# An f32 key table, an earlier mask turn and later register loads in a cross-attention and expert kernel

## The edit

`rowkey` becomes f32: 3072 elements per partition as before, in twice the bytes of the same arena; GpSimd's memset and iotas write it and VectorE's compare reads it in that type, and `pick` stays bf16. On TensorE the turn of the first mask goes between the two halves of the first keys, ahead of the small matmul for the shift, and VectorE copies the turned mask before it computes `shift_col`. TensorE's register loads of `n` and `partial` move from before the first keys and the branch to just ahead of the loop.

```diff
-        rowkey = arenaB[:, 1:4, :].rearrange("p a b -> p (a b)")[:, 0:1536].bitcast(BF16)
+        rowkey = arenaB[:, 1:4, :].rearrange("p a b -> p (a b)")
...
+            dve.wait_ge(s["mt"], 2)
+            nc.vector.tensor_copy(maskT[:, 0, :], maskT_ps).then_inc(s["mc"], 1)
             dve.wait_ge(s["bd_row"], 1)
             dve.wait_ge(s["rowkey"], len(COMBOS) + 4)
             nc.vector.tensor_tensor(shift_col[:, :], bank[:, 3, 64:65], shift_rows[:, :], ALU.mult).then_inc(s["bias"], 1)
-            dve.wait_ge(s["mt"], 2)
-            nc.vector.tensor_copy(maskT[:, 0, :], maskT_ps).then_inc(s["mc"], 1)
...
-            n = pe.value_load(plan[0:1, 64:65], min_val=1, max_val=T)
             pe.wait_ge(s["kch"], 4)
             pe.wait_ge(s["pick"], 1)
             pe.sem_inc(s["mt"], 1)
             first_keys(0, 4)
+            mask_turn(0)
             pe.wait_ge(s["bd"], 9)
             mm(bank[:, 3, 64:65], ones[0:1, 0:P], bound[0:1, 3:4], start=True, stop=True).then_inc(s["bd_row"], 1)
             first_keys(4, G)
-            mask_turn(0)
             pe.wait_ge(s["gen_ready"], 1)
-            partial = pe.value_load(plan[0:1, 66:67], min_val=0, max_val=T)
             general = pe.value_load(plan[0:1, 65:66], min_val=0, max_val=1)
...
+            n = pe.value_load(plan[0:1, 64:65], min_val=1, max_val=T)
+            partial = pe.value_load(plan[0:1, 66:67], min_val=0, max_val=T)
             with pe.If(partial):
                 with pe.Fori(0, partial) as i:
                     tile_steps(i, True)
```

## The computation

```python
def xattn(query, ctx, mask, Wq, bq, Wk, bk, Wv, bv, Wo, bo):
    q, k, v = heads(query @ Wq.T + bq), heads(ctx @ Wk.T + bk), heads(ctx @ Wv.T + bv)
    scores = einsum('bhqd,bhkd->bhqk', q, k) / sqrt(8)
    scores = where(mask, finfo.min, scores)          # True hides a key
    return merge(softmax(scores) @ v) @ Wo.T + bo

x = x + xattn(layernorm(x), ctx, mask, ...)          # x (1, 1024, 128), ctx (1, 6404, 128)
n = layernorm(x)
probs, idx = top_k(softmax(n @ gate_w.T), 2)         # 8 experts, 128 -> 512 -> 128
x = x + sum_k probs[k] * (gelu(n @ w1[idx[k]] + b1[idx[k]]) @ w2[idx[k]] + b2[idx[k]])
```

## Baseline

| | before |
|---|---|
| measured time | 331.22 us (331.13 to 331.49) |
| profiled execution, its own time | 331.22 us |
| its span | 329.5 us |
| PE busy | 258.2 us (78%) |
| ACT busy | 231.5 us (70%) |
| DVE busy | 172.0 us (52%) |
| POOL busy | 78.6 us (24%) |
| mean granted clock of TensorE | 0.93 of full speed |

### Profiler output for the unedited kernel

How to read it: one execution, slowest core, us unless ns; L and a number is a source line. 1 busy time by engine, 2 the same in 40 slices (tenths; PEclk the granted TensorE clock), 3 DMA queues, 4 the chain that set the end, 5 groups by cost and what they waited for, 6 DMA issues and landing times.

```text
span 329.5 us, 6252 instructions
## 1 busy us (share of the span) xinstructions
PE 258.2 (78%) x1856; PEld 125.8 (38%) x1856; DVE 172.0 (52%) x422; ACT 231.5 (70%) x365; POOL 78.6 (24%) x134
## 2 busy tenths in 40 slices
PE   2689858599999998989999999985474079999940
PEld 2455535212212121212222222234463079898940
DVE  4798952235453535354535454448751327676622
ACT  4348674489999999999999999961794025555520
POOL 8892002000100100000101000402057604444430
PEclk9999995789999999999999999999898569999995
DMA  7999680010101010101001010199301171101114
GB/s 201 371 400 402 204 172 2 17 29 2 40 0 39 12 28 12 28 12 27 21 19 26 14 32 8 40 374 270 54 33 49 49 186 34 33 26 33 34 35 187
DMA packets 28931, 29.29 MB, mean 89 GB/s; under 512 B 15262, under 2 KB 22834, under 8 KB 28785
## 3 DMA queue, kind: packets, MB, share of 16 engines
q1 hardware_dynamic: 27456, 26.21, 26.3%
q0 software_dynamic: 1456, 2.86, 2.8%
HBM read 21.62 MB, written 7.45 MB: 88 GB/s over the span
## 4 chain that ended last, share of the span: by engine, by line
issue 29%; PE 25%; ACT 16%; DVE 12%; POOL 5%; SPq 5%; DMA 4%; DVEq 2%; ACTq 1%; POOLq 0%
ACT w2T L996 8%; ACT arenaB L996 8%; PE bank L1282 7%; PE bank L1401 5%; PE bank L1264 5%; SPq L318 4%; PE bank L1409 3%; POOL qS L380 2%; DVE arenaC L528 2%; DVE arenaB L899 2%; SPq L290 1%; PE bank L1170 1%; DMA x_sb<-in_x_dram 1%; DMA arenaA<-ys_dram 1%; DVE arenaB L905 1%
## 5 line engine op out<-in xcount | busy, mean ns | idle before, releaser
L716 DVE TENSOR_TENSOR arenaA<-bank,arenaA 128x512 f32<-128x512 f32 x80 | 55.2, 690 | 81.7 <-PE bank L1282 81.7
L996 ACT ACTIVATE arenaB<-bank 128x1024 f32<-128x1024 f32 x80 | 77.5, 1022 | 7.6 <-PE bank L1264 5.6
L996 ACT ACTIVATE w2T<-bank 128x1024 f32<-128x1024 f32 x80 | 76.7, 1028 | 2.9 <-PE bank L1264 1.6
L1264 PE MATMUL bank<-qS,keys 64*128 64x512 bf16 x324 | 63.7, 395 | 13.0 <-ACT w2T L996 5.7
L1264 PEld LDWEIGHTS bank<-qS,keys 64*128 64x128 bf16 x324 | 15.3, 93 | 101.3 <-ACT w2T L996 50.1
L1026 ACT ACTIVATE mask_u<-bank,arenaB 128x128 f32<-128x128 f32 x92 | 26.3, 369 | 39.2 <-PE bank L1401 39.2
L1282 PE MATMUL bank<-arenaB,vcur 128*32 128x512 f32 x320 | 44.3, 627 | 1.1
L1282 PE MATMUL bank<-w2T,vcur 128*32 128x512 f32 x320 | 42.6, 605 | 0.0
L402 POOL CAST keep<-flags 128x1 f32 x11 | 2.1, 189 | 143.7 <-DVE arenaC L628 143.0
L472 POOL DMA_INDIRECT ys_dram<-arenaB,mask_u x23 | 22.3, 969 | 34.9 <-DVE arenaB L905 34.9
L1401 PE MATMUL bank<-arenaB 128*128 128x128 f32 x184 | 27.2, 295 | 2.3 <-DVE arenaB L891 2.3
(11 more groups left out here) (300 smaller groups left out, 319.1 us busy)
## 6 DMA issues: line engine op xcount, KB each, us to landing
mask_u<-in_L_ffn_w_dram SPq DMA_DIRECT2D x2, 2048.0 KB, 10.4
mask_u<-in_mask_BxSxS_bk_dram SPq DMA_DIRECT2D x6, 560.5 KB, 12.5
ctx_sb<-in_ctx_dram SPq DMA_DIRECT2D x3, 768.0 KB, 13.2
qS<-qparts_dram SPq DMA_DIRECT2D x4, 448.0 KB
mask_u<-in_mask_BxSxS_bk_dram SPq DMA_DIRECT2D x6, 240.0 KB, 11.3
keys_in<-kparts_dram SPq DMA_DIRECT2D x40, 32.0 KB
mask_u<-in_mask_BxSxS_bk_dram SPq DMA_DIRECT2D x1, 1121.0 KB, 7.6
xs_dram<-w1T SPq DMA_DIRECT2D x2, 520.0 KB, 17.1
```

What stands on the lines that cost most here:

```text
L716: nc.vector.tensor_tensor(a, bank[:, 4 + k % 2, :], a, ALU.add).then_inc(s["ac"], 1)
L996: nc.scalar.activation(probs[u % 8], bank[:, 2 * (u % 2):2 * (u % 2) + 2, :].rearrange("p a b -> p (a b)"), ACT.Exp, scale=SCALE).then_inc ...
L1264: last = mm(bank[:, 2 * (u % 2) + a, :], keys[rows, g, :], qS[rows, g, cols], start=not hides, stop=True, tile_position=(64 * a, 0))
```

## Measured

The kernel now needs 0.85% more time.

The changed kernel takes 333.37 us (median of 20 runs) against 330.87 us (20 runs of the kernel before), a ratio of 1.0085 with a 95% interval of 1.0063 to 1.0106. Times 331 us that is +2.8 us, between +2.1 and +3.5. One run of the changed kernel (357.29 us) and one of the kernel with the loads alone (335.38 us) lie over 1.5% above their kernel's fastest, count as slow and are left out of the ratios and means.

The account below looks back on a forecast made before the run. The prediction placed all three changes ahead of the tile loop on the chain that ended last, with ScalarE busy without a break in the loop; 0.8 + 0.9 - 0.1 = 1.6 us gave 332.8 us, range 331.3 to 334.1.

Parts of the forecast that it names:

- The compare in f32 doubles its own time and holds up GpSimd's memset by as much: Ahead of the tile loop: compare for `pick` grows about 0.85 us, second memset with it; 0.8 us reach the chain.
- Two register loads in the standing time ahead of the loop: On TensorE, between the last small matmul and the loop's first matmul: two loads lengthen the 3.43 us stand by about 0.9 us.
- The mask turn gives 0.1 us: Ahead of the first masked matmul: the earlier turn's 0.70 us copy no longer ends there; gain 0.1 us, 0.4 at best.
- Nothing later takes it back: In the tile loop: the delay ahead of it stays whole, since ScalarE is busy there without a break.
- The way to faster that was named: Ahead of the loop: compare misses memsets, frees 0.7 us of GpSimd; loads hide; mask turn gives 0.4 us: 330.1 us; faster 0.08.

## Afterwards

### Why the prediction was right, and where a size was off

The main cause of the measured +2.8 us is two delays of about 0.8 us each in front of the tile loop, from the f32 key table and from the register loads, and a third part of about 1 us that goes with a lower granted clock of TensorE (a mean of 0.921 over the runs, against 0.926 to 0.929 before). The first two are shown by the traces and by kernels with one step changed; how the change brings the third is not shown. With the table alone the kernel was 0.9 us slower, with the loads alone 2.0 us, with the mask turn alone 0.4 us faster; taking the table back from the changed kernel left +1.0 us, putting the loads back left +1.9 us. These figures are good to about 1 us. The forecast (332.8 us, range 331.3 to 334.1, slower with chance 0.72) holds the measured 333.37 us; its sum of +1.6 us is the two delays and the mask turn, +1.7 us at equal clock, and has no term for the clock.

- **The compare in f32 doubles its own time and holds up GpSimd's memset by as much: +0.8 us on the chain.** Right, within 0.05 us. The compare went from 4.34 to 5.14 us and the memset beside it from 4.21 to 5.01 us; VectorE's next wait for GpSimd stayed 0.93 us. GpSimd's first memset ends at 18.77 us, and 0.82 us of the compare lie behind that in bf16 and 1.62 us in f32. The Trainium skill, VectorE: DVE Perf Modes, section "The perf-mode tier table", puts a `tensor_scalar` in SBUF at 4x in bf16 and at 2x in fp32; by that rule the part behind the memset doubles, and the trace agrees (0.82 to 1.62 us). The GPSIMD Engine Reference of the Trainium skill, section "Specifications", says that GpSimd shares its SBUF interfaces with VectorE and contends with VectorE instructions in a two-port mode or with two SBUF inputs; that the first memset takes 3.50 us beside the compare, and the second, of the same size, 4.21 us before and 5.01 us after, agrees with contention.
- **Two register loads in the standing time ahead of the loop cost 0.9 us.** The mechanism was right and the direct price near it. TensorE's stand ahead of the loop was 4.34 us in the changed kernel, 4.23 us with the loads alone and 4.08 us with all but the table. With the loads at their old place it was 3.43 us before, 3.09 us with the table alone, 2.97 us with the loads put back and 2.67 us with the mask turn alone. The means differ by 1.2 us; by time at one clock the loads cost 0.8 us. Nothing was gained at the old place: without them there the first masked matmul waited 1.25 instead of 0.88 us for the mask copy.
- **The mask turn gives 0.1 us.** The sign agrees with what was measured, but the mechanism was half seen: the prediction looked at TensorE and VectorE alone. From the start of the first keys to that of the last small matmul ahead of the loop (L1303 before, L1301 after) pass 8.45 us, give or take 0.01, in all four kernels with the early turn, because GpSimd's copy of the next context tile, which follows the later `shift_col`, holds TensorE's projection 7.5 us behind the first keys. With the old order it was 9.40, 9.74 and 9.55 us where the clock was low on that way and 7.90 us where it was high. So the early turn saves about 1 us at 1.2 GHz and loses 0.5 us at 2.4 GHz; in the timed runs -0.4 us, an interval that also holds zero.
- **Nothing later takes it back, since ScalarE is busy without a break in the loop.** It isn't taken back, but the reason holds only behind the loop's start. In the first 4 us of the loop TensorE runs at 1.2 GHz and ScalarE is busy for 2.38 us, in the kernel before as in the changed one, and the loop takes 158.11 and 158.23 us. Here a cure shows: with 16 matmuls of no use in the gap ahead of the loop, in the kernel with the loads alone, the clock stayed at 2.4 GHz, the loop went from 157.91 to 156.30 us, and the loss from +2.0 to +0.5 us (each good to about 1 us). TensorE: Matmul & The Clock Gate of the Trainium skill, section "What's actually happening", says that the low clock is the default and activity lifts it; the filled gap agrees.
- **The missing term.** The sum prices work and waits at one clock. The runs show +1.7 us at equal clock and about 1 us more that goes with the lower mean clock; 0.83 us of that kind stand in the one trace of the changed kernel, where the small matmuls from 43.5 us on ran at 1.2 instead of 2.4 GHz.
- **The way to faster that was named** was an f32 compare that doesn't meet the memsets, loads that hide in the stand, and 0.4 us from the mask turn. The first two didn't come about (5.14 us beside the memsets, a stand of 4.34 us). The third is what the mask turn alone measured, with an interval that holds zero; at equal clock it is 0.2 us.

What stays open is how the change lowers the mean clock. The one trace of the changed kernel has an early fall of the clock, at about 43 us, but so have two kernels with the table in bf16 (the loads alone, and the same with the gap filled), and the table alone has none. In all three traces TensorE's query projection at 15 us, ahead of every moved step, had been short (1.98 to 2.37 us against 2.75 to 3.31 us in the other five), so that it came sooner to its next wait. In these eight traces the fall thus goes with how the execution began and not with an edit; that the timed runs of the changed kernel have the lower clock is not explained. The clock over the whole span, which each run records, can't tell one stretch from another.

### What to carry to other kernels

A gap in which TensorE waits for registers and branches can cost more than its own length: in all seven kernels with the gap left empty, the loop's first 4 us ran at a mean clock of 0.50 to 0.61, and the loop was 0.8 to 1.9 us longer than with the gap filled. So read the granted clock of the stretch behind a gap, and read it in the kernel before too, as the cost may stand there already; work of no use that the engine can do beside the loads may be cheaper than the gap. The type of a constant table is a time, and beside a busy GpSimd it is charged on both engines. When an order of small steps is changed, follow what the step that moved back releases on the other engines, not only what the step that moved forward gains.

### What the runs showed of the hardware that was not expected

- The 32 recorded matmuls of the filler (16 calls in f32, 3.84 us in all) and TensorE's two register loads and branches ran at the same time: the loop began 3.80 us after the last useful matmul with the filler and 4.23 us without it.
- The stand ahead of the loop with the same instructions in it varied from 2.67 to 3.43 us between four kernels that differ only elsewhere. Why was not tried.
- How much of the loop's start runs at 1.2 GHz isn't set by the length of the stand alone: after a stand of 3.43 us (before) and of 4.34 us (changed) ScalarE lost the same. In the kernel with the loads put back (stand 2.97 us) the granted clock was 0.50 from 61 to 65 us and 0.64 from 65 to 69 us; in the kernel with the table alone (stand 3.09 us) it was 0.59 and 0.99:

```profile
61.00:65.00 4.00, 3.06 (x14) 0.56 (x16) 1.15 (x6) 1.94 (x2) 0.82 (x3) 0.59 0.13 29
65.00:69.00 4.00, 3.48 (x26) 0.60 (x22) 1.41 (x3) 3.57 (x4) 0.00 (x0) 0.99 0.15 34
```

These are the stretches of the table alone. The time from the loop's start to the turn of the sums was 157.43 us there (61.94 to 219.37) and 158.08 us with the loads put back (62.35 to 220.43). Over the seven kernels with the gap empty it lay between 157.13 us (mask turn alone, 61.29 to 218.42) and 158.23 us (the changed kernel), and it was 156.30 us with the gap filled.
